# Layer norm ahead of two 16-head attentions: raw rows turned, centred query weights, the deviation multiplied in at the eviction of q

## The chip, the cores and the metric

One Trainium2 chip (trn2), one core of it. The metric is the device time of one execution of the whole program in microseconds; less is better.

## The reference

A chain of four blocks, each an attention and a mixture of experts, over x of 32 sequences of 128 rows with 128 features. Every part takes the layer norm of x and adds its result to x. The change touches the first attention (cross, to a context of 96 features) and the third (masked). What they compute, cut to that:

```python
def _layernorm(x, axis=-1, eps=1e-05):
    m = jnp.mean(x, axis=axis, keepdims=True)
    v = jnp.var(x, axis=axis, keepdims=True)
    return (x - m) / jnp.sqrt(v + eps)

def _L0_xattn_ref(x, y, wq, bq, wk, bk, wv, bv, wo, bo):   # cross, 16 heads of 8
    q, k, v = x @ wq.T + bq, y @ wk.T + bk, y @ wv.T + bv
    ...
    attn = jax.nn.softmax(score, axis=-1)
    ...
    return out @ wo.T + bo

def _L2_xattn_ref(x, y, pad_mask, Wq, Wkv):                # masked, 16 heads of 8
    q = (x @ Wq.T)
    kv = (y @ Wkv.T)
    ...
    attn = jnp.where(pad_mask[:, None, :, None], attn, jnp.float32(-1000000000.0))
    attn = jax.nn.softmax(attn, axis=-1)
    ...

x = x + _L0_xattn_ref(_layernorm(x), ctx_768, ...)
...
x = x + _L2_xattn_ref(_layernorm(x), ctx_768, mask_BxS_bk0, ...)
```

## The kernel before

All of x lies in SBUF for the whole program (tile X, 128 rows by 32 sequences by 128 features). The program is a row of phases, each a function that returns what every engine does in it; each engine runs the phases one after the other, and semaphores hold the engines together. Three phases come from `attention16` (L309): the cross attention (`a0_`, kind "cross"), the masked one (`a2_`, kind "masked") and a causal self attention (`b2_`, kind "self", called causal in the code), which the change leaves as it is. The routing of the expert part that follows runs inside the cross phase (`post`).

An item is one sequence, 32 in a phase. The order of the work is written out by hand: in tick t every engine does, in a fixed order, one step each of several items, step S with lag l for item t - l (`unrolled`, L65; the lags F, L and O stand at L317 to L320). The engines run their instructions strictly in that order, and a step that waits holds up all that stands behind it on its engine.

What happens to one item in the cross and the masked phase, in the names of the code:

- VectorE takes the statistics of its rows (`stats` L262, `aggregate` L270), GpSimd makes the reciprocal deviation rstd (`rsqrt` L277, two small instructions, the second a power), VectorE normalises the rows into h (`norm` L283, the instruction is L288).
- TensorE turns h by a matmul with the identity (`pe_hT` L397, the instruction is L404) into the PSUM bank FR, ScalarE copies it to SBUF as hT (`a_hT` L935, L942), TensorE multiplies hT by the query weights and the turned context by the key and value weights into FR (`pe_qkv` L406, L415 and L416; a matmul of fp32 shows as two).
- VectorE evicts FR (`v_qkv` L594): in the cross phase q and k in one addition of their biases over 256 columns (L603) and v in another (L616); in the masked phase q times the mask column `keep` (L606), k as a copy (L608), v as a copy (L619).
- TensorE turns q and k (`pe_turn`), VectorE spreads k over a masked tile kx (`v_kx` L707, L709), ScalarE copies q (`a_qT` L916, L918), TensorE multiplies the scores (`pe_scores` L452, L463), VectorE takes their maxima in two halves (`v_max` L712, L717).
- VectorE and GpSimd split q and k in high and low parts (`high`, `g_low`), TensorE stacks them (`turn_stack`, L430), ScalarE copies the stacks to qS in four instructions (`a_qS` L926, L932) and to kS; then scores the other way round, exponentials, values, normalisation by the sums, projection, and VectorE's residual (`v_residual` L747, L751).

VectorE's order in a tick (L795 to L821): kx, statistics of a new item, high, the heads' turn, `norm`, first maximum, aggregate, heads, `v_qkv`, residual, second maximum. ScalarE's order (L987 on): qT, qS, hT, the routing's copies, kS, two exponentials. In the cross phase GpSimd adds the output bias to X behind `norm` (`g_bias` L858). SP loads the next context tiles when a projection has ended (L354 to L370).

Of the kernel before, what the change touches and what calls it, by code (L numbers as in the profile page):

```python
# [18 lines left out]
ALU = mybir.AluOpType  # L19
# [3 lines left out]
B, T, D, C = 32, 128, 128, 96  # L23
RING = 4
# [40 lines left out]
def unrolled(last):  # L65

    def tick(t):
        return lambda lag: Item((t - lag) // RING, (t - lag) % RING) if 0 <= t - lag < B else None
    for t in range(B + last):
        yield tick(t)  # L70

def build(nc, a, out):
    ctx = ExitStack()
    with ctx:
# [17 lines left out]
        X = sb("X", [T, GROUPS, RING, D])  # L93
# [3 lines left out]
        w = {}  # L97
# [154 lines left out]
        x_begin, x_rest = sem("x_begin"), sem("x_rest")  # L252
        X_BEGIN = 2

        def stat_stages(at):

            s_st, s_rs, s_h = sem("stats"), sem("rstd"), sem("h")
            s_bn, s_ve, s_hps = sem("bn"), sem("ve"), sem("hps")

            rows_in = X[:].rearrange("t g s d -> t (g s) d")  # L260

            def stats(v, it, hooked=False):  # L262
                if due(it.n - RING + 1):
                    v.wait_ge(s_h, at(s_h, it.n - RING + 1))
                if isinstance(it.n, int) and it.n == X_BEGIN * RING:
                    v.wait_ge(x_rest, 16)
                row = rows_in[:, it.n, :] if hooked else X[:, it.g, it.s, :]
                v.bn_stats(bn[:, it.s, :], row).then_inc(s_bn, 1)

            def aggregate(v, it):  # L270

                if isinstance(it.n, int):
                    v.wait_ge(s_bn, at(s_bn, it.n + 1))
                v.bn_aggr(mv[:, it.s, :], bn[:, it.s, :]).then_inc(s_st, 1)  # L275

            def rsqrt(q, it):  # L277
                q.wait_ge(s_st, at(s_st, it.n + 1))
                q.tensor_tensor(ve[:, it.s, :], mv[:, it.s, 1:2], eps_t[:, 0:1], ALU.add).then_inc(s_ve, 1)  # L279
                q.wait_ge(s_ve, at(s_ve, it.n + 1))  # L280
                q.tensor_tensor(rstd[:, it.s, :], ve[:, it.s, :], neg_half[:, 0:1], ALU.pow).then_inc(s_rs, 1)  # L281

            def norm(v, it, dst):  # L283
                if due(it.n - RING + 1):
                    v.wait_ge(s_hps, at(s_hps, it.n - RING + 1))
                v.wait_ge(s_bn, at(s_bn, following(it, 2)))
                v.wait_ge(s_rs, at(s_rs, it.n + 1))
                v.tensor_scalar(dst, X[:, it.g, it.s, :], mv[:, it.s, 0:1], rstd[:, it.s, :],  # L288
                                ALU.subtract, ALU.mult).then_inc(s_h, 1)
            return stats, aggregate, rsqrt, norm, s_h  # L290

# [16 lines left out]
        def attention16(p, before, kind, post=None):  # L309
# [26 lines left out]
            s_av, s_rec, s_o = sem("av"), sem("rec"), sem("o")  # L336
            s_tv, s_on = sem("values_turned"), sem("values_normed")
            s_out, s_xb, s_done = sem("out"), sem("xb"), sem("done")
            stats, aggregate, rsqrt, norm, s_h = stat_stages(at)
            s_added = sem("yd") if causal else s_done  # L340
            s_fr = sem("fr_read") if causal else s_v
            s_y, s_ms = own("h", "ms")
# [53 lines left out]

            def pe_hT(e, it):  # L397
                issued["hT"] += 1
                e.wait_ge(s_h, at(s_h, it.n + 1))
                before_it = it.n - (L - F) + 1  # L400
                if due(before_it):
                    e.wait_ge(s_kx, at(s_kx, before_it))
                    e.wait_ge(s_qT, at(s_qT, before_it))
                e.transpose(FR[:, 0:T], h[:, it.s, :], ident[:, :]).then_inc(s_hps, 1)  # L404

            def pe_qkv(e, it):  # L406
                issued["qkv"] += 1
                if post:
                    post["pe_read_by_a"](e)
                e.wait_ge(s_hT, at(s_hT, it.n + 1))  # L410
                if causal:
                    m = e.matmul(FR[:, 0:192], hT[:, it.s, :], w[p + "wqkv"][:, :], start=True, stop=True)
                else:
                    e.wait_ge(s_ctx[it.s], at(s_ctx[it.s], 16 * (it.g + 1)))
                    e.matmul(FR[:, 0:D], hT[:, it.s, :], w[p + "wq"][:, :], start=True, stop=True)  # L415
                    m = e.matmul(FR[:, D:3 * D], ctxT[:, it.s, :], w[p + "wkv"][:, :], start=True, stop=True)  # L416
                m.then_inc(s_qkv, 1)
# [106 lines left out]
            def tensor(e):  # L524
# [6 lines left out]
                if causal:  # L531
                    for item in unrolled(last):
# [28 lines left out]
                        if it := item(O):  # L561
                            pe_out(e, it)
                else:
                    for item in unrolled(last):
                        if it := item(L):
                            pe_turn(e, it)
# [27 lines left out]
            def v_qkv(e, it):  # L594
# [2 lines left out]
                if due(it.n - 1):  # L597
                    e.wait_ge(s_turn, at(s_turn, it.n - 1))
                e.wait_ge(s_qkv, at(s_qkv, it.n + 1))
                src = FR[:, 0:2 * D]  # L600
                dst = qk[:, it.s % 2].rearrange("p a h d -> p (a h d)")
                if has_bias:
                    e.tensor_tensor(dst, src, w[p + "bqk"][:, :], ALU.add).then_inc(s_qkf, 1)  # L603
                if masked:

                    e.tensor_scalar(qk[:, it.s % 2, 0].rearrange("p h d -> p (h d)"), FR[:, 0:D],  # L606
                                    keep[:, it.g, it.s:it.s + 1], None, ALU.mult)
                    e.tensor_copy(qk[:, it.s % 2, 1].rearrange("p h d -> p (h d)"), FR[:, D:2 * D])\  # L608
                     .then_inc(s_qkf, 1)
                if due(it.n - RING + 1):  # L610
                    e.wait_ge(s_av, at(s_av, it.n - RING + 1))
# [135 lines left out]
            def v_residual(e, it):  # L747
# [2 lines left out]
                e.wait_ge(s_out, at(s_out, it.n + 1))  # L750
                e.tensor_tensor(X[:, it.g, it.s, :], X[:, it.g, it.s, :], TP[1][:, 0:D], ALU.add).then_inc(s_done, 1)  # L751

            def v_post_rows(e, item):
                if (it := item(O + post["STATS"])) and not causal:
                    e.wait_ge(s_added, at(s_added, it.n + 1))
                post["v_rows"](e, item, O)

            def vector(e):
# [35 lines left out]
                else:  # L794
                    for item in unrolled(last):  # L795
                        if it := item(L):
                            v_kx(e, it)
                        if it := item(0):
                            stats(e, it)
                        if it := item(F + 1):  # L800
                            high(e, it)
                        if it := item(O):
                            v_heads_back(e, it)
                        if it := item(1):
                            norm(e, it, h[:, it.s, :])
                        if post:
                            v_post_rows(e, item)
                        if it := item(L):
# [47 lines left out]
                 .then_inc(s_done, 1)  # L856

            def g_bias(e, it):  # L858
                e.wait_ge(s_h, at(s_h, it.n + 1))
                e.tensor_tensor(X[:, it.g, it.s, :], X[:, it.g, it.s, :], w[p + "bo"][:, :], ALU.add)\  # L860
                 .then_inc(s_xb, 1)

# [96 lines left out]
            def scalar(e):  # L959
# [26 lines left out]
                else:  # L986
                    for item in unrolled(last if post else L + 3):  # L987
# [14 lines left out]
                        if causal and post and (it := item(O + post["STATS"])):  # L1002
                            e.wait_ge(s_added, at(s_added, it.n + 1))
                            post["a_squares"](e, it)
            totals(stats=B, rstd=B, h=B, bn=B, ve=B, hps=B, hT=B, qkv=B, qkf=B * (2 if causal else 1), v=B,
                   hi=B, lo=2 * B, turn=B, kx=B, qT=B, tk=B, kS=B, tq=B, qS=B, s=2 * B, mx=2 * B,
                   st=2 * B, exp=2 * B, av=B, rec=B, values_turned=B, values_normed=2 * B, o=B, out=B, done=B,
                   pad=n_pad)
            if projected and not causal:
                totals(xb=B)  # L1010
            if causal:
                totals(h2=B, ms=4 * B, rope=5 * B, fr_read=B, sum=B, rs3=B, gate=B, eg=B, gt=B, yb=B,
                       yd=B, wo_half=1)
            else:
                totals(**{f"ctx{i}": 16 * GROUPS for i in range(RING)})
# [1809 lines left out]
```

## Time and profile before

| | us |
|---|---|
| median of 3 runs | 1824.63 (1824.45 to 1835.13) |
| the profiled execution | 1831.73 |
| its span | 1829.9 |
| TensorE busy | 1485.4 (81%) |
| VectorE busy | 1305.2 (71%) |
| ScalarE busy | 976.8 (53%) |
| GpSimd busy | 855.1 (47%) |

The profile is of one execution; its span goes from the first to the last instruction. Busy time is summed over all phases, which have different limits. The cross phase's items lie at 13 to about 250 us, the masked phase's at 731 to 969 us.

### The profile page before, as it was taken

How to read it: one execution, taken by the hardware profiler on the slowest of the kernel's cores; microseconds unless marked ns; L12 is line 12 of the kernel's file. 1: busy time of each engine (PE TensorE's matmuls, PEld its weight loads, DVE VectorE, ACT ScalarE, POOL GpSimd, SP SyncE). 2: the span in 40 equal slices, each digit the busy share in tenths (PEclk: the TensorE clock that was granted, in tenths of full speed). 3: DMA queues.
4: the chain of work that ended last, by engine and by line, in shares of the span. 5: the costliest groups of instructions: out<-in, count | busy, mean ns of one | idle time of the engine just before them, and what ended most of it. 6: DMA issues, size and time to landing. Idle time of an engine off the chain costs nothing. (4 is left out here: it accounts for less than half of the span.)

```text
span 1829.9 us, 37634 instructions
## 1 busy us (share of the span) xinstructions
PE 1485.4 (81%) x11614; PEld 1154.5 (63%) x11614; DVE 1305.2 (71%) x4152; ACT 976.8 (53%) x2017; POOL 855.1 (47%) x1432
## 2 busy tenths in 40 slices
PE   5999957967898998888885988888667899999740
PEld 3666637955787777555553555555467799899630
DVE  4899952267877777688875788888556678888622
ACT  2788834546343343577772777888533344444310
POOL 2446653375100000233325687898644555665426
PEclk9999968989899999799985999999879899999965
DMA  6776216611000000000000000000066000000043
GB/s 209 239 258 228 64 39 224 192 51 37 3 1 1 1 1 1 8 9 9 9 3 1 1 1 2 6 7 9 18 192 192 15 14 15 20 21 18 28 137 90
DMA packets 60976, 108.56 MB, mean 59 GB/s; under 512 B 11715, under 2 KB 49748, under 8 KB 59988
## 3 DMA queue, kind: packets, MB, share of 16 engines
q1 hardware_dynamic: 54644, 93.67, 16.1%
q0 software_dynamic: 6144, 12.60, 2.3%
q8 instruction: 92, 1.51, 0.3%
q14 instruction: 96, 0.79, 0.1%
HBM read 89.72 MB, written 52.17 MB: 78 GB/s over the span
## 5 line engine op out<-in xcount | busy, mean ns | idle before, releaser
L717 DVE TENSOR_REDUCE parts<-PS 128x8 fp32r<-128x1024 f32 x192 | 234.5, 1221 | 43.8 <-PE PS L463 39.7
L955 ACT ACTIVATE P<-PS 128x1024 f32<-128x1024 f32 x192 | 198.3, 1033 | 71.2 <-PE PS L478 71.2
L932 ACT CAST qS<-PS 32x512 fp32r<-32x512 f32 x384 | 221.2, 576 | 8.6 <-PE PS L430 5.3
L1806 DVE SCALAR_TENSOR_TENSOR X<-PS,wt,X 128x128 f32 (+1 forms) x480 | 134.6, 344 | 46.1 <-PE PS L1649 39.7
L1938 ACT ACTIVATE P<-PS,w_f_b 128x512 f32<-128x512 f32 x128 | 88.0, 687 | 142.8 <-PE PS L1630 141.0
L1649 PEld LDWEIGHTS PS<-w_f_w,P 128*128 128x128 f32 x1024 | 130.1, 193 | 40.0 <-issue 28.0
L279 POOL TENSOR_TENSOR ve<-mv,eps_t 128x1 f32<-128x1 f32 x160 | 30.4, 190 | 265.4 <-DVE mv L275 264.9
L1649 PE MATMUL PS<-w_f_w,P 128*128 128x128 f32 x1024 | 142.0, 283 | 13.9 <-DVE X L1806 12.3
L430 PE MATMUL PS<-ident_r,parts 128*128 128x128 f32 x768 | 127.2, 295 | 30.7 <-issue 26.4
L478 PE MATMUL PS<-qS,kS 128*128 128x512 f32 x384 | 149.7, 445 | 1.1 <-ACT P L955 0.9
L430 PEld LDWEIGHTS PS<-ident_r,parts 128*128 128x128 f32 x768 | 106.6, 202 | 54.9 <-issue 43.8
L846 POOL TENSOR_TENSOR rrs<-rsq,neg_half 128x20 f32<-128x20 f32 x32 | 113.7, 3552 | 41.4 <-DVE rsq L647 41.3
L494 PE MATMUL PS<-P,vx 128*32 128x128 f32 x3072 | 127.4, 286 | 4.4 <-ACT P L955 4.4
L463 PE MATMUL PS<-kx,qT 32*128 32x512 f32 x384 | 101.5, 524 | 2.2 <-ACT qT L918 2.2
L494 PEld LDWEIGHTS PS<-P,vx 128*32 128x32 f32 x3072 | 74.5, 111 | 38.7 <-issue 26.6
L281 POOL TENSOR_TENSOR rstd<-ve,neg_half 128x1 f32<-128x1 f32 x160 | 89.6, 560 | 12.5
L827 POOL TENSOR_TENSOR parts<-qk,parts 128x128 fp32r<-128x128 f32 x192 | 84.0, 458 | 7.4 <-DVE parts L705 6.4
L1861 POOL TENSOR_TENSOR ve<-mv,eps_t 128x4 f32<-128x4 f32 x8 | 1.6, 200 | 179.0 <-DVE mv L1717 179.0
L478 PEld LDWEIGHTS PS<-qS,kS 128*128 128x128 f32 x384 | 66.3, 200 | 21.7 <-ACT P L955 16.6
L924 ACT CAST kS<-PS 128x512 fp32r<-128x512 f32 x96 | 56.8, 592 | 41.8 <-PE PS L430 41.7
L2460 POOL DMA_INDIRECT hs<-hD,idx x64 | 68.2, 1065 | 13.6 <-issue 11.9
L2577 POOL DMA_INDIRECT G<-hs,idx x64 | 63.3, 990 | 22.9 <-issue 15.4
(303 smaller groups left out, 4299.9 us busy)
## 6 DMA issues: line engine op xcount, KB each, us to landing
P<-in_f_blob SPq DMA_DIRECT2D x12, 578.0 KB, 5.2
Y<-in_f_blob SPq DMA_DIRECT2D x11, 578.0 KB, 5.4
ctxT<-in_ctxT SPq DMA_DIRECT2D x128, 48.0 KB, 1.7
tok<-hs SPq DMA_DIRECT2D x46, 128.0 KB, 3.2
hs<-yo SPq DMA_DIRECT2D x46, 128.0 KB, 3.9
P<-in_f_blob SPq DMA_DIRECT2D x12, 450.0 KB, 4.4
Y<-in_f_blob SPq DMA_DIRECT2D x11, 450.0 KB, 4.5
w_f_w<-in_f_w SPq DMA_DIRECT2D x2, 1024.0 KB, 5.6
```

The lines of the kernel that those rows point to most:

```text
L281: q.tensor_tensor(rstd[:, it.s, :], ve[:, it.s, :], neg_half[:, 0:1], ALU.pow).then_inc(s_rs, 1)
L430: m = e.matmul(TP[which][:, g * T:(g + 1) * T], parts[:, it.s, which, 4 * g:4 * g + 4, :, :].rearrange("p h c d -> p (h c d)"), ident_r[:, ...
L463: m = e.matmul(S_ps[:, i, :], qT[r:r + 32, it.s, :], kx[r:r + 32, it.s % 2, :, :].rearrange("p j t -> p (j t)"), start=not causal, stop=True)
L478: m = e.matmul(ST_ps[:, i, :], kS[:, it.s % 2, g, :], qS[:, it.s % 2, g, :, :].rearrange("p j t -> p (j t)"), start=not causal, stop=True)
L494: m = e.matmul(OB[32 * g:32 * g + 32, pair * T:(pair + 1) * T], vx[:, it.s, 128 * j + 32 * g:128 * j + 32 * g + 32], P[:, it.s % 2, 4 * g ...
L717: e.tensor_reduce(parts[:, it.s, 0, 8 * half:8 * half + 8, 3, 0], S_ps[:, :, :].rearrange("p i (j t) -> p (i j) t", t=T), AXX, ALU.max)\
L846: e.tensor_tensor(rrs[:, :], rsq[:, :], neg_half[:, 0:n_heads], ALU.pow).then_inc(s_rs3, 1)
L932: m = e.copy(qS[r, it.s % 2, :, j, :], TP[0][r, :].rearrange("p (g t) -> p g t", g=4))
L955: e.activation(P[:, it.s % 2, 8 * half:8 * half + 8, :].rearrange("p h t -> p (h t)"), ST_ps[:, :, :].rearrange("p j n -> p (j n)"), ACT.E ...
L1649: m = e.matmul(YP[(n_steps * b + x) % 2][:, s * T:(s + 1) * T], lhs, w2[:, x, t * D:(t + 1) * D], start=(t == 0), stop=(t == tiles - 1))
L1806: m = e.scalar_tensor_tensor(out=X_s, in0=rows, scalar=wt[:, b, s, x:x + 1], in1=X_s, op0=ALU.mult, op1=ALU.add)
L1938: e.activation(gt[:, (x % 2) * tiles + t, :], ZP[i % 4][:, :], ACT.Gelu if kind == "gelu" else ACT.Relu, bias=b1[:, x, t:t + 1]).then_inc( ...
```

## The change

In the cross and the masked phase, the rows are no longer normalised before they are turned. TensorE turns the rows of X themselves. The mean is taken out of the weights: at the start of the phase TensorE multiplies the query weights by a matrix of ones, which gives every row the sum of the columns, and VectorE subtracts a 128th of it from the weights, once (`pe_column_sums`, `v_centre`, new). x times these weights is (x - mean) times the old ones. The factor rstd is multiplied in where VectorE evicts q. `norm` and h are left out in these two phases; the statistics stay. The causal phase and the other attentions keep theirs.

```diff
-        def stat_stages(at):
+        def stat_stages(at, used=None):
...
+            s_used = used or s_h
+
             def stats(v, it, hooked=False):
                 if due(it.n - RING + 1):
-                    v.wait_ge(s_h, at(s_h, it.n - RING + 1))
+                    v.wait_ge(s_used, at(s_used, it.n - RING + 1))
...
-            stats, aggregate, rsqrt, norm, s_h = stat_stages(at)
+            stats, aggregate, rsqrt, norm, s_h = stat_stages(at, None if causal else s_qkf)
+            s_centred = sem("centred")
...
             def pe_hT(e, it):
                 issued["hT"] += 1
-                e.wait_ge(s_h, at(s_h, it.n + 1))
+                if causal:
+                    e.wait_ge(s_h, at(s_h, it.n + 1))
+                elif kind == "cross" and isinstance(it.n, int) and it.n == X_BEGIN * RING:
+                    e.wait_ge(x_rest, 16)
...
-                e.transpose(FR[:, 0:T], h[:, it.s, :], ident[:, :]).then_inc(s_hps, 1)
+                rows = h[:, it.s, :] if causal else X[:, it.g, it.s, :]
+                e.transpose(FR[:, 0:T], rows, ident[:, :]).then_inc(s_hps, 1)
+
+            def pe_column_sums(e):
+                e.matmul(OB[:, 0:D], ones[:, :], w[p + "wq"][:, :], start=True, stop=True).then_inc(s_centred, 1)
...
                     e.wait_ge(s_ctx[it.s], at(s_ctx[it.s], 16 * (it.g + 1)))
+                    if isinstance(it.n, int) and it.n == 0:
+                        e.wait_ge(s_centred, at(s_centred, 2))
                     e.matmul(FR[:, 0:D], hT[:, it.s, :], w[p + "wq"][:, :], start=True, stop=True)
...
                 else:
+                    pe_column_sums(e)
                     for item in unrolled(last):
...
                 e.wait_ge(s_qkv, at(s_qkv, it.n + 1))
-                src = FR[:, 0:2 * D]
-                dst = qk[:, it.s % 2].rearrange("p a h d -> p (a h d)")
+                e.wait_ge(s_rs, at(s_rs, it.n + 1))
+                q, k = (qk[:, it.s % 2, which].rearrange("p h d -> p (h d)") for which in range(2))
                 if has_bias:
-                    e.tensor_tensor(dst, src, w[p + "bqk"][:, :], ALU.add).then_inc(s_qkf, 1)
+                    e.scalar_tensor_tensor(out=q, in0=FR[:, 0:D], scalar=rstd[:, it.s, :], in1=w[p + "bqk"][:, 0:D],
+                                           op0=ALU.mult, op1=ALU.add)
+                    e.tensor_tensor(k, FR[:, D:2 * D], w[p + "bqk"][:, D:2 * D], ALU.add).then_inc(s_qkf, 1)
                 if masked:
 
-                    e.tensor_scalar(qk[:, it.s % 2, 0].rearrange("p h d -> p (h d)"), FR[:, 0:D],
-                                    keep[:, it.g, it.s:it.s + 1], None, ALU.mult)
-                    e.tensor_copy(qk[:, it.s % 2, 1].rearrange("p h d -> p (h d)"), FR[:, D:2 * D])\
+                    e.tensor_scalar(q, FR[:, 0:D], rstd[:, it.s, :], keep[:, it.g, it.s:it.s + 1],
+                                    ALU.mult, ALU.mult)
+                    e.tensor_copy(k, FR[:, D:2 * D])\
                      .then_inc(s_qkf, 1)
...
+            def v_centre(e):
+
+                e.wait_ge(s_centred, at(s_centred, 1))
+                e.scalar_tensor_tensor(out=w[p + "wq"][:, :], in0=OB[:, 0:D], scalar=-1.0 / D, in1=w[p + "wq"][:, :],
+                                       op0=ALU.mult, op1=ALU.add).then_inc(s_centred, 1)
...
                         if it := item(0):
                             stats(e, it)
+                            if isinstance(it.n, int) and it.n == 0:
+                                v_centre(e)
...
-                        if it := item(1):
-                            norm(e, it, h[:, it.s, :])
...
             def g_bias(e, it):
-                e.wait_ge(s_h, at(s_h, it.n + 1))
+                e.wait_ge(s_hps, at(s_hps, it.n + 1))
+                e.wait_ge(s_bn, at(s_bn, it.n + 1))
```

VectorE in the middle of the masked phase, from one eviction of q to the next, with the semaphores that each instruction waits for (and the wait instructions ahead of it). Before:

```order
L606 TENSOR_SCALAR qk<-PS,keep 128x128 [waits qkv,turn,lo]
L608 COPY qk<-PS 128x128
L619 COPY vx<-PS 128x4x4x8 [waits av]
L751 TENSOR_TENSOR X<-X,PS 128x128 [waits out]
L717 TENSOR_REDUCE parts<-PS 128x8 [waits s]
L709 TENSOR_TENSOR kx<-PS,jmask 128x512 [waits turn]
L268 BN_STATS bn<-X 128x6 [waits h]
L705 CAST parts<-qk 128x32x24 [waits qkf,tq]
L745 STREAM_TRANSPOSE oT<-oN 128x128 [waits values_normed,out]
L288 TENSOR_SCALAR h<-X,mv,rstd 128x128 [waits rstd,bn,hps]
L717 TENSOR_REDUCE parts<-PS 128x8 [waits s,tq]
```

The same stretch after (line numbers are 15 higher; L621 is the eviction of q, L732 the maximum):

```order
L621 TENSOR_SCALAR qk<-PS,rstd,keep 128x128 [waits qkv,rstd,turn,lo]
L623 COPY qk<-PS 128x128
L634 COPY vx<-PS 128x4x4x8 [waits av]
L766 TENSOR_TENSOR X<-X,PS 128x128 [waits out]
L732 TENSOR_REDUCE parts<-PS 128x8 [waits s]
L724 TENSOR_TENSOR kx<-PS,jmask 128x512 [waits turn]
L270 BN_STATS bn<-X 128x6 [waits qkf]
L720 CAST parts<-qk 128x32x24 [waits qkf,tq]
L760 STREAM_TRANSPOSE oT<-oN 128x128 [waits values_normed,out]
L732 TENSOR_REDUCE parts<-PS 128x8 [waits s,tq]
```

L288 is gone, nothing took its place, and the eviction of q names rstd as an input and waits for four semaphores instead of three. In the cross phase the eviction of q and k, one row before, is two rows after:

```order
L603 TENSOR_TENSOR qk<-PS,w_a_bqk 128x256 [waits qkv,turn,lo]
L616 TENSOR_TENSOR vx<-PS,w_a_bv 128x4x4x8 [waits av]
L751 TENSOR_TENSOR X<-X,PS 128x128 [waits out,xb]
L717 TENSOR_REDUCE parts<-PS 128x8 [waits s]
L709 TENSOR_TENSOR kx<-PS,jmask 128x512 [waits turn]
```

and after (L616 is now q, L618 k, L631 v):

```order
L616 SCALAR_TENSOR_TENSOR qk<-PS,rstd,w_a_bqk 128x128 [waits qkv,rstd,turn,lo]
L618 TENSOR_TENSOR qk<-PS,w_a_bqk 128x128
L631 TENSOR_TENSOR vx<-PS,w_a_bv 128x4x4x8 [waits av]
L766 TENSOR_TENSOR X<-X,PS 128x128 [waits out,xb]
L732 TENSOR_REDUCE parts<-PS 128x8 [waits s]
L724 TENSOR_TENSOR kx<-PS,jmask 128x512 [waits turn]
```

One instruction more stands between the projection and kx, and the wait for rstd. TensorE at the start of the cross phase, before:

```order
L404 MATMUL PS<-ident,h 128x128 [waits consts_ready,a0_weights,bf_ready,pad,h,x_begin]
L415 MATMUL PS<-w_a_wq,hT 128x128 [waits ctx0,hT]
L416 MATMUL PS<-w_a_wkv,ctxT 128x256
L424 MATMUL PS<-ident,qk 128x128 [waits qkf,v]
L424 MATMUL PS<-ident,qk 128x128
```

and after (L414 is the column sums, L411 the turn of the rows, L427 the projection of q):

```order
L414 MATMUL PS<-w_a_wq,ones 128x128 [waits a0_weights,consts_ready,pad,bf_ready,x_begin]
L411 MATMUL PS<-ident,X 128x128
L427 MATMUL PS<-w_a_wq,hT 128x128 [waits centred,ctx0,hT]
L428 MATMUL PS<-w_a_wkv,ctxT 128x256
L436 MATMUL PS<-ident,qk 128x128 [waits qkf,v]
L436 MATMUL PS<-ident,qk 128x128
```

The turn has lost its wait for h; the column sums stand ahead of it, and the first projection waits until the weights are centred.

## Rows read from the trace of the kernel before

**Rows 1.** Busy time by stage; window, length, busy us and count per engine, clock, DMA.

```profile
80.00:120.00 40.00, 36.52 (x366) 25.86 (x366) 37.16 (x109) 32.25 (x62) 19.18 (x54) 1.00 0.68 223
...
780.00:830.00 50.00, 43.53 (x434) 27.83 (x422) 43.36 (x105) 39.85 (x70) 15.66 (x45) 1.00 0.03 8
```

**Rows 2.** Timeline of one masked item; start, length, engine, line, operation, idle before and releaser.

```profile
836.84 0.35 DVE L606 TENSOR_SCALAR qk<-PS,keep 128x128 f32<-128x128 f32 x1 [0.63 <-POOL parts L827]
837.11 0.28 DVE L608 COPY qk<-PS 128x128 f32<-128x128 f32 x1
...
838.83 0.68 DVE L709 TENSOR_TENSOR kx<-PS,jmask 128x512 fp32r<-128x512 f32 x1
...
839.55 0.27 ACT L918 CAST qT<-PS 128x128 fp32r<-128x128 f32 x1 [0.50 <-DVE kx L709]
...
839.74 2.34 ACT L932 CAST qS<-PS 32x512 fp32r<-32x512 f32 x4
...
840.16 0.50 PE L463 MATMUL PS<-kx,qT 32*128 32x512 f32 x2
840.31 0.31 DVE L288 TENSOR_SCALAR h<-X,mv,rstd 128x128 f32<-128x128 f32 x1
...
840.76 1.23 DVE L717 TENSOR_REDUCE parts<-PS 128x8 fp32r<-128x1024 f32 x1
...
842.11 0.27 ACT L942 COPY hT<-PS 128x128 f32<-128x128 f32 x1
...
842.43 0.49 PE L415 MATMUL PS<-w_a_wq,hT 128*128 128x128 f32 x2 [0.37 <-ACT hT L942]
...
842.75 0.60 PE L416 MATMUL PS<-w_a_wkv,ctxT 128*128 128x256 f32 x2
...
843.49 0.35 DVE L606 TENSOR_SCALAR qk<-PS,keep 128x128 f32<-128x128 f32 x1 [0.63 <-POOL parts L827]
```

**Rows 3.** Timeline of one cross item, the eviction and the projection ahead of it.

```profile
122.36 0.42 DVE L603 TENSOR_TENSOR qk<-PS,w_a_bqk 128x256 f32<-128x256 f32 x1 [0.30 <-PE PS L416]
...
122.70 0.28 DVE L616 TENSOR_TENSOR vx<-PS,w_a_bv 128x128 f32<-128x128 f32 x1
...
128.32 0.60 PE L416 MATMUL PS<-w_a_wkv,ctxT 128*128 128x256 f32 x2
...
129.06 0.42 DVE L603 TENSOR_TENSOR qk<-PS,w_a_bqk 128x256 f32<-128x256 f32 x1
```

**Rows 4.** Single lines of VectorE: count, duration ns least/median/most, first and last start.

```profile
L684 DVE TENSOR_SCALAR h<-Y,rstd x32: 262/264/288, 973.5 to 1270.0; 128x128 f32<-128x128 f32 x32
...
L677 DVE TENSOR_SCALAR Y<-X,mv,rstd x32: 336/337/626, 970.8 to 1262.8; 128x128 f32<-128x128 f32 x32
...
L1116 DVE SCALAR_TENSOR_TENSOR X<-PS,mx,X x32: 350/352/352, 385.7 to 455.2; 128x128 f32<-128x128 f32 x32
```

**Rows 5.** Two separate wait instructions of VectorE's sequencer, the same view.

```profile
L599 DVEq EVENT_SEMAPHORE  x60: 49/50/50, 32.4 to 943.2; - x60
...
L690 DVEq EVENT_SEMAPHORE  x28: 21/21/21, 1072.1 to 1313.2; - x28
```

**Rows 6.** Timeline of the start of the cross phase.

```profile
13.12 0.29 DVE L268 BATCH_NORM_STATS2 bn<-X 128x6 f32<-128x128 f32 x1
...
15.25 0.45 PE L404 MATMUL PS<-ident,h 128*128 128x128 f32 x1 [15.25 <-DVE h L288]
...
17.41 0.79 PE L415 MATMUL PS<-w_a_wq,hT 128*128 128x128 f32 x2 [1.72 <-ACT hT L942]
...
18.00 1.06 PE L416 MATMUL PS<-w_a_wkv,ctxT 128*128 128x256 f32 x2
...
19.09 0.42 DVE L603 TENSOR_TENSOR qk<-PS,w_a_bqk 128x256 f32<-128x256 f32 x1 [3.90 <-PE PS L416]
```

**Rows 7.** Timeline of the start of the masked phase.

```profile
731.25 0.29 DVE L268 BATCH_NORM_STATS2 bn<-X 128x6 f32<-128x128 f32 x1 [1.36 <-issue]
...
733.34 0.45 PE L404 MATMUL PS<-ident,h 128*128 128x128 f32 x1 [4.37 <-DVE h L288]
```

More of the change, by code:

```diff
@@ L1004, in scalar @@
                             post["a_squares"](e, it)
-            totals(stats=B, rstd=B, h=B, bn=B, ve=B, hps=B, hT=B, qkv=B, qkf=B * (2 if causal else 1), v=B,
+            totals(stats=B, rstd=B, bn=B, ve=B, hps=B, hT=B, qkv=B, qkf=B * (2 if causal else 1), v=B,
                    hi=B, lo=2 * B, turn=B, kx=B, qT=B, tk=B, kS=B, tq=B, qS=B, s=2 * B, mx=2 * B,
@@ L1010, in attention16 @@
                 totals(xb=B)
+            if not causal:
+                totals(centred=2)
             if causal:
-                totals(h2=B, ms=4 * B, rope=5 * B, fr_read=B, sum=B, rs3=B, gate=B, eg=B, gt=B, yb=B,
+                totals(h=B, h2=B, ms=4 * B, rope=5 * B, fr_read=B, sum=B, rs3=B, gate=B, eg=B, gt=B, yb=B,
                        yd=B, wo_half=1)
```

## The prediction

> **What bounds the kernel now.** I read the page first, then the busy time by stage, then the timeline of one item in each of the two stages that the change touches, then single lines for prices. The stage view shows VectorE as good as full in the cross stage, 37.16 of 40 us, and 43.36 of 50 us in the masked one, with TensorE close beside it [rows 1]. So a reader could expect that 64 normalisations less on VectorE are time won. The timeline says otherwise. Take one item of the masked stage, from one eviction of q (L606 at 836.84) to the next (843.49), 6.65 us [rows 2]. Follow what each step waits for: from L606 VectorE works without idle until it builds kx at 838.83 (1.99 us: q, k, v, residual, the second maximum); kx ends at 839.51; ScalarE's qT starts at 839.55, its four copies qS at 839.74 and take 2.34, and behind them in ScalarE's queue stands the copy hT at 842.11; TensorE multiplies q at 842.43 and k, v at 842.75, which end at 843.35; L606 starts 0.14 later. That is a ring, v_qkv, kx, qT, qS, hT, pe_qkv, v_qkv, and its length is the period. The normalisation (L288 at 840.31) isn't in it. It stands in a stretch where VectorE has time: the maximum behind it starts at 840.76, when the scores of 840.16 are just there (0.50 us of matmul and the hand-over), and VectorE then idles 0.63 before L606. The turned block is needed on ScalarE only at 842.11, 1.3 us after L288 could have let it go.
>
> The releaser that the row names for L606, GpSimd's parts, is a wait of several semaphores put down to one. I read it as TensorE: 843.35 to 843.49 is 0.14, and in the cross stage the eviction L603 at 129.06 stands the same 0.14 behind the end of L416 (128.32 and 0.60), although there VectorE's row shows no idle [rows 3]. In both stages the q eviction starts when the projection ends, so what counts is what the change does inside the ring.
>
> **The change, part by part.** Prices are start to start, since an instruction's end lies over the next one's beginning: L606 lasts 0.35 and the next starts after 0.27 [rows 2], L603 lasts 0.42 and the next starts after 0.34 [rows 3]. So a slot is the duration less 0.08.
>
> 1. The normalisation goes, 32 times in each stage: 0.31 less 0.08, a slot of 0.23. Outside the ring, so worth nothing while the ring is the longer path; VectorE's idle ahead of the maximum and of L606 grows instead. ScalarE's qS hides it.
>
> 2. Cross eviction. Before: one addition over q and k together, slot 0.34. After: a scalar_tensor_tensor over q and an addition over k. A scalar_tensor_tensor from PSUM with one scalar from memory lasts 0.352 at L1116 [rows 4], slot 0.27; the addition of 128 columns lasts 0.28 at L616, slot 0.20 [rows 3]. Together 0.47, that is 0.13 more per item, in the ring. Nothing covers it: residual, maximum and kx stand behind it on the same engine, and ScalarE waits for kx.
>
> 3. Masked eviction. The same instruction gets a second scalar from memory. One such scalar lasts 0.264 at L684, two last 0.337 at L677 [rows 4], both on SBUF; on PSUM the first one shows the same step (L608 without any 0.28, L606 with one 0.35). So 0.07 more per item; bounds 0 and 0.07.
>
> 4. One more wait. The order shows four semaphores ahead of the eviction where three stood, the late one (qkv) first, so that whatever follows it is paid after the projection's end. Before, the first item has one wait and starts 0.03 after the end of L416 (18.00 and 1.06, then 19.09) [rows 6]; from the third item on there are three and it is 0.14. The difference of 0.11 is one separate wait instruction, which takes 0.05 itself at L599 [rows 5], and 0.06 of handing over. A wait that finds its semaphore reached takes 0.02 at L690 [rows 5]; with the same hand-over a second one costs 0.08. Bounds: 0 (it is swallowed) and 0.11 (the whole price again). I take 0.08, on 30 items of each stage. The rstd that it asks for is long there: GpSimd makes it an item earlier.
>
> The Trainium skill, "VectorE: DVE Perf Modes", section "The DRAIN you can't avoid", holds that semaphores between VectorE instructions cost nothing extra and that instructions alone count. By the rows it is 0.03 against 0.14 for the same eviction, so here a wait does cost. By that rule point 4 would be nothing and the sum 4.8 us smaller, an outcome that stands below as the cheap rival.
>
> 5. The start of each stage. Before, TensorE's first turn waits for statistics, GpSimd's power and the normalisation: it ends at 15.70 in the cross stage and at 733.79 in the masked one, while VectorE was free to begin at 13.12 and at 731.25 [rows 6, 7]. After, TensorE begins there with the column sums, the same matmul as L415 (a pair, 0.79, and the next one may start after 0.59 [rows 6]), and then turns x, 0.45: end at about 14.3 and 732.4. That is 1.4 us won in each stage. The centring (one scalar_tensor_tensor, 0.35) ends at about 0.8 + 0.4 after the begin, before hT is copied, so the copy hides it, and in the cross stage the table load in front of that copy does. The statistics are held up behind it by about 1 us, but rstd is asked for only when the projection ends, 1.65 us after L415. Bounds: 0 and 2 us a stage.
>
> 6. Other waits. The turn no longer waits for h, but the copy behind it waits for qS anyway. The bias on GpSimd now waits for the turn, which comes before GpSimd gets to it. The statistics wait for the eviction three items back. SP's loads of the context go out when the projection ends, as before, and are used four items later. No DMA is added.
>
> **Sum.** Cross: 32 x 0.13 + 30 x 0.08 = 6.6. Masked: 32 x 0.07 + 30 x 0.08 = 4.6. Starts: 2 x 1.4 = 2.8 off. Net 8.4 us slower. On the profiled execution, 1831.73, that is 1840.1; that execution lies 7.1 above the median of the runs, and as both stages have the same items in each, I put the 8.4 on the median: 1833.0, or 0.5%. About 1%, 18 us, is what a measurement here can tell from no change.
>
> **Rivals.** (a) The cheap one: the added wait and the second scalar cost nothing. Then 32 x 0.13 - 2.8 = 1.4 us, 1826.0. For it: the sequencer may run ahead. Against: the 0.03 and 0.14.
>
> (b) Faster: VectorE is the bound after all. Then every item gains its slot of 0.23 less what is added, 0.10 in the cross and 0.16 in the masked stage, 8.3 us, and the starts' 2.8: 1813.5. For it: 37.16 of 40 us. Against: the 0.14 in both stages, and VectorE's idle of 0.63. It decides from the point where the eviction starts later than 0.14 behind the projection in most items of the trace of before.
>
> (c) Much slower: TensorE, which now waits longer in each item, loses its clock. The projection takes 0.92 at full clock (842.43 to 843.35 [rows 2]) and 1.65 at the start of the kernel (17.41 to 19.06 [rows 6]); 0.73 over 64 items is 47 us, and with the 8.4 it is 1880. For it: TensorE's share falls by some 3%. Against: the granted clock is 1.00 in the masked stage with TensorE busy 87%, and the cross stage would come down from 91% only to 88% [rows 1]. It decides if the granted clock in the middle of a stage leaves 1.00.
>
> **How the numbers follow.** The forecast 0.72, (a) 0.20, (b) 0.05, (c) 0.03. The bounds of points 3 to 5 give 32 x 0.13 - 4 = 0.2 at the lowest and 4.2 + 2.2 + 60 x 0.11 = 13.0 at the highest, 1825 to 1838. The runs of before alone differ by 10.7 us, so I add 1 below and 4 above: 1824 to 1842, which holds (a) and leaves out (b) and (c). All but (c) lie within 1%: faster 0.01, slower 0.05 with what chance adds, same 0.94.
>
> **What would show it.** Right: in the middle of each stage the eviction of q starts about 0.22 behind the end of the projection instead of 0.14; the period goes from 6.65 to about 6.80 in the masked stage and from 6.70 to about 6.90 in the cross stage; VectorE's busy time falls while its idle grows; the first projection starts 1.4 us earlier. Wrong: periods that shrink (b), a distance that stays 0.14 (a), or a granted clock under 1.00 in the middle (c).

## The result, and the profile after

The kernel after takes 1836.62 us (median of 20 runs, 1827.65 to 1844.40), the kernel before 1829.23 us (20 runs, 1824.45 to 1836.41). The ratio is 1.0035 with a 95% interval of 1.0023 to 1.0047, so 4 to 9 us more, within the 1% that was forecast. The profiled executions are 1838.34 and 1831.73 us, 6.6 apart, with spans of 1836.5 and 1829.9.

Line numbers shift: v_qkv's eviction of q is now L616 (cross) and L621 (masked), k is L618 and L623, v L631 and L634, kx L724, the maximum L732, qT L940, qS L954, hT L964, the projection L427 and L428, the turn L411, the column sums L414, the centring L771. Busy time by stage of the kernel after, the two stretches of [rows 1]:

```profile
80.00:120.00 40.00, 35.79 (x349) 25.56 (x350) 35.76 (x107) 31.14 (x58) 19.02 (x53) 1.00 0.67 220
780.00:830.00 50.00, 42.67 (x421) 27.46 (x420) 41.55 (x97) 38.15 (x66) 14.66 (x42) 1.00 0.03 9
```

VectorE's busy time falls from 37.16 to 35.76 and from 43.36 to 41.55 us, and the kernel is slower: what went was not on the path. TensorE's granted clock stays at 1.00 in both stretches. Now the timeline of one masked item, to set beside [rows 2]:

```profile
846.93 0.41 DVE L621 TENSOR_SCALAR qk<-PS,rstd,keep 128x128 f32<-128x128 f32 x1 [0.80 <-POOL parts L848]
847.26 0.28 DVE L623 COPY qk<-PS 128x128 f32<-128x128 f32 x1
...
848.98 0.68 DVE L724 TENSOR_TENSOR kx<-PS,jmask 128x512 fp32r<-128x512 f32 x1
...
849.69 0.27 ACT L940 CAST qT<-PS 128x128 fp32r<-128x128 f32 x1 [0.63 <-DVE kx L724]
...
849.89 2.34 ACT L954 CAST qS<-PS 32x512 fp32r<-32x512 f32 x4
...
850.90 1.23 DVE L732 TENSOR_REDUCE parts<-PS 128x8 fp32r<-128x1024 f32 x1 [0.36 <-PE PS L475]
...
852.26 0.27 ACT L964 COPY hT<-PS 128x128 f32<-128x128 f32 x1
...
852.58 0.49 PE L427 MATMUL PS<-w_a_wq,hT 128*128 128x128 f32 x2 [0.48 <-ACT hT L964]
...
852.90 0.60 PE L428 MATMUL PS<-w_a_wkv,ctxT 128*128 128x256 f32 x2
...
853.71 0.41 DVE L621 TENSOR_SCALAR qk<-PS,rstd,keep 128x128 f32<-128x128 f32 x1 [0.81 <-POOL parts L848]
```

Follow the ring again: q's eviction is now 0.41 long and k starts 0.33 behind it instead of 0.27. VectorE idles 0.36 ahead of the maximum, where the normalisation stood, and 0.80 instead of 0.63 ahead of the eviction. The projection ends at 853.50 and the eviction starts at 853.71, 0.21 later where it was 0.14. One cross item, beside [rows 3]:

```profile
128.49 0.60 PE L428 MATMUL PS<-w_a_wkv,ctxT 128*128 128x256 f32 x2
...
128.63 0.55 POOL L283 TENSOR_TENSOR rstd<-ve,neg_half 128x1 f32<-128x1 f32 x1
...
129.29 0.35 DVE L616 SCALAR_TENSOR_TENSOR qk<-PS,rstd,w_a_bqk 128x128 f32<-128x128 f32 x1 [0.36 <-POOL rstd L283]
129.56 0.28 DVE L618 TENSOR_TENSOR qk<-PS,w_a_bqk 128x128 f32<-128x128 f32 x1
129.75 0.28 DVE L631 TENSOR_TENSOR vx<-PS,w_a_bv 128x128 f32<-128x128 f32 x1
```

From q to v is now 0.46 where it was 0.34. The row names GpSimd's rstd as releaser; this would be a trap, since that rstd is the next item's (the second experiment shows that the one asked for is never late). Over all items, taken from the same timeline (median of the 13th to the 30th item's starts of the q eviction): the period is 6.883 us in the cross stage (before 6.694) and 6.780 in the masked one (6.652), 0.189 and 0.128 more. The distance from the projection's end is 0.206 and 0.210 (before 0.137 and 0.140). The separate wait instructions ahead of the eviction, the view of [rows 5]: count, least, median and most ns, first and last start.

```profile
L612 DVEq EVENT_SEMAPHORE  x60: 21/21/21, 31.0 to 948.5; - x60
...
L613 DVEq EVENT_SEMAPHORE  x64: 21/50/50, 15.5 to 948.6; - x64
```

There are now two (for qkv, L612, and for rstd, L613), where L599 stood alone. How long such an instruction lasts doesn't tell what it costs: the fourth experiment comes back to it. Last the start of the cross stage, beside [rows 6]:

```profile
13.21 0.77 PE L414 MATMUL PS<-w_a_wq,ones 128*128 128x128 f32 x2 [13.21 <-DVE region L2733]
13.77 0.42 PE L411 MATMUL PS<-ident,X 128*128 128x128 f32 x1
...
15.91 0.80 PE L427 MATMUL PS<-w_a_wq,hT 128*128 128x128 f32 x2 [1.72 <-ACT hT L964]
...
16.50 1.06 PE L428 MATMUL PS<-w_a_wkv,ctxT 128*128 128x256 f32 x2
17.60 0.35 DVE L616 SCALAR_TENSOR_TENSOR qk<-PS,rstd,w_a_bqk 128x128 f32<-128x128 f32 x1 [2.81 <-PE PS L428]
```

The first turn ends at 14.19, the first eviction starts at 17.60 instead of 19.09: 1.49 us won. In the masked stage, counted from the end of the memset of the pads (733.59 after, 731.16 before), the first eviction starts 3.20 us behind it instead of 4.74: 1.54 won.

**Where the 6.6 us of the profiled executions are.** From the first to the 32nd eviction the cross stage takes 214.94 us (before 210.57), the masked one 211.86 (207.37): 4.37 and 4.49 more. The two starts take 1.49 and 1.54 off. That is 5.8 of the 6.6.

### The profile page after: what moved, and what is told of

Its sections match the earlier page's. It is cut to its first block and busy times, and to the rows that moved or that the text cites. A ratio compares the mean times of both kernels' runs of the same rounds, so it can differ in the third digit from the quotient of the medians.

```text
span 1836.5 us, 37644 instructions
## 1 busy us (share of the span) xinstructions
PE 1486.8 (81%) x11618; PEld 1154.8 (63%) x11618; DVE 1294.8 (71%) x4122; ACT 977.2 (53%) x2017; POOL 854.5 (47%) x1432
## 5 line engine op out<-in xcount | busy, mean ns | idle before, releaser
L732 DVE TENSOR_REDUCE parts<-PS 128x8 fp32r<-128x1024 f32 x192 | 234.3, 1220 | 53.8 <-PE PS L475 53.3
L954 ACT CAST qS<-PS 32x512 fp32r<-32x512 f32 x384 | 221.2, 576 | 8.8 <-PE PS L442 5.4
L1673 PE MATMUL PS<-w_f_w,P 128*128 128x128 f32 x1024 | 142.1, 283 | 13.8 <-DVE X L1830 12.0
```

Of the source, the lines that this page charges most:

```text
L732: e.tensor_reduce(parts[:, it.s, 0, 8 * half:8 * half + 8, 3, 0], S_ps[:, :, :].rearrange("p i (j t) -> p (i j) t", t=T), AXX, ALU.max)\
L954: m = e.copy(qS[r, it.s % 2, :, j, :], TP[0][r, :].rearrange("p (g t) -> p g t", g=4))
L1673: m = e.matmul(YP[(n_steps * b + x) % 2][:, s * T:(s + 1) * T], lhs, w2[:, x, t * D:(t + 1) * D], start=(t == 0), stop=(t == tiles - 1))
```

## The experiments

Two theories stood against each other for the period. Mine: a ring through ScalarE in which the new instructions and the wait lie and the normalisation doesn't. The rival: VectorE is the bound, and something else eats the gain. For the start, whether what is won at the first item lasts. "Period" and "distance" are medians as above, cross stage first.

**e1: the normalisation put back** into the kernel after, at its old place on VectorE; nothing reads what it writes, and GpSimd's bias waits for it as before.

```diff
+                        if it := item(1):
+                            norm(e, it, h[:, it.s, :])
```

> The changed kernel with the old normalisation put back on VectorE in its old place, 32 times in each of the two stages; its result h is read by nobody. Ring theory (the eviction of q waits for the projection, and the normalisation stands outside that ring): the period stays at 6.88 us in the cross and 6.78 us in the masked stage, the eviction still starts 0.21 behind the projection, span 1836.5 within 3 us. Rival (VectorE's work sets the period): each period grows by a slot of 0.23 us, to 7.11 and 7.01, span some 15 us longer.

Measured (one run): periods 6.884 and 6.778, the same as without it; 1839.90 us, with the kernel before at 1829.96 beside it. The timeline of a masked item of e1:

```profile
848.72 0.31 DVE L290 TENSOR_SCALAR h<-X,mv,rstd 128x128 f32<-128x128 f32 x1
...
849.17 1.23 DVE L732 TENSOR_REDUCE parts<-PS 128x8 fp32r<-128x1024 f32 x1
...
851.15 0.60 PE L428 MATMUL PS<-w_a_wkv,ctxT 128*128 128x256 f32 x2
...
851.96 0.41 DVE L621 TENSOR_SCALAR qk<-PS,rstd,keep 128x128 f32<-128x128 f32 x1 [0.79 <-POOL parts L850]
```

The normalisation fills just the idle ahead of the maximum, and the 0.79 ahead of the eviction stays. It is worth nothing in either stage; the VectorE rival falls for these two kernels.

**e2: the wait for rstd taken out of v_qkv** and put ahead of the first maximum, where VectorE has time.

```diff
-                e.wait_ge(s_rs, at(s_rs, it.n + 1))
...
+                        if it := item(F):
+                            e.wait_ge(s_rs, at(s_rs, it.n + 1))
```

> The changed kernel with the wait for rstd taken from the eviction and put in front of the first maximum of the same tick, on the same engine; the eviction is left with three waits. Price of a separate wait: the eviction starts 0.14 behind the projection instead of 0.21, periods 6.81 (cross) and 6.71 (masked), about 4 us off the span. Rival (the profile's releaser is right, and it is rstd from GpSimd that comes last): VectorE now stands in front of the maximum until rstd is there, the distance and the periods don't shrink. Rival (the added work alone made the loss): periods stay at 6.88 and 6.78.

Measured (one run): periods 6.817 and 6.714, distances 0.136 and 0.141, 1832.74 against 1829.96. So the wait costs 0.066 in each item, all of it in the distance, and rstd is not late even when asked for earlier. A masked item of e2, to set beside the 0.21 above (851.89 to 852.02):

```profile
851.29 0.60 PE L428 MATMUL PS<-w_a_wkv,ctxT 128*128 128x256 f32 x2
...
852.02 0.41 DVE L620 TENSOR_SCALAR qk<-PS,rstd,keep 128x128 f32<-128x128 f32 x1 [0.73 <-POOL parts L849]
```

**e5: the old count of evictions, with the four waits.** This kernel leaves out the multiplication by rstd in the cross stage and the one by the mask in the masked stage.

```diff
-                    e.scalar_tensor_tensor(out=q, in0=FR[:, 0:D], scalar=rstd[:, it.s, :], in1=w[p + "bqk"][:, 0:D],
-                                           op0=ALU.mult, op1=ALU.add)
-                    e.tensor_tensor(k, FR[:, D:2 * D], w[p + "bqk"][:, D:2 * D], ALU.add).then_inc(s_qkf, 1)
+                    e.tensor_tensor(qk[:, it.s % 2].rearrange("p a h d -> p (a h d)"), FR[:, 0:2 * D],
+                                    w[p + "bqk"][:, :], ALU.add).then_inc(s_qkf, 1)
...
-                    e.tensor_scalar(q, FR[:, 0:D], rstd[:, it.s, :], keep[:, it.g, it.s:it.s + 1],
-                                    ALU.mult, ALU.mult)
+                    e.tensor_scalar(q, FR[:, 0:D], rstd[:, it.s, :], None, ALU.mult)
```

> The changed kernel with the old instructions at the eviction: in the cross stage one addition over q and k, which leaves the reciprocal deviation out; in the masked stage one scalar instead of two, which leaves the mask out. All four waits stay. Slot theory: the periods shrink by what the instructions had added, 0.12 in the cross stage (to 6.76) and 0.06 to 0.07 in the masked one (to 6.72), and the distance from the projection to the eviction stays 0.21. Rival (waits alone made the loss): periods stay at 6.88 and 6.78.

Measured (one run): periods 6.762 and 6.720, distances unchanged at 0.205 and 0.208, 1831.83 against 1829.96. So the instructions cost 0.121 in a cross item and 0.060 in a masked one. With e2's 0.066 the parts make 0.187 and 0.126 of the measured 0.189 and 0.128: nothing is left over.

```diff
             def v_qkv(e, it):
+                e.wait_ge(s_qkv, at(s_qkv, it.n + 1))
                 if due(2 * (it.n - 1)):
...
-                e.wait_ge(s_qkv, at(s_qkv, it.n + 1))
```

> The changed kernel with the same four waits at the eviction in another order: the late one (the projection's) is carried by the eviction itself, the three others stand ahead of it and find their semaphores reached. Theory (what is paid behind the late semaphore is the separate wait instructions): the eviction starts 0.04 behind the projection instead of 0.21, periods 6.72 (cross) and 6.61 (masked); over 30 items of each stage 10 us less, ratio to the kernel before 0.998. Rival (each wait costs wherever it stands, or VectorE is the bound once the ring is shorter): periods above 6.80 and 6.70, ratio above 1.000.

> The kernel before, with the order of the waits at the eviction changed in the same way and nothing else. Ring theory: distance 0.04 instead of 0.14, periods 6.59 (cross) and 6.55 (masked), 6 us less, ratio 0.9967. Rival (in the cross stage VectorE, which still has the normalisation, is as long as the ring and becomes the bound): the masked period 6.55 all the same, the cross period no lower than 6.65, 3 to 4 us less, ratio 0.998.

Measured: e3 1826.48 us (12 runs, the kernel before 1830.63 in 35), ratio 0.9975 [0.9959, 0.9991], periods 6.718 and 6.608, distances 0.039 and 0.040. e4 1826.03 us (12 runs), ratio 0.9970 [0.9952, 0.9988], periods 6.633 and 6.551. A masked item of e3:

```profile
850.92 0.60 PE L428 MATMUL PS<-w_a_wkv,ctxT 128*128 128x256 f32 x2
...
851.56 0.41 DVE L621 TENSOR_SCALAR qk<-PS,rstd,keep 128x128 f32<-128x128 f32 x1 [0.62 <-PE PS L428]
```

The distance is 0.04 with four semaphores as with three: the waits that are met beforehand cost nothing. The length of the wait instructions doesn't show this. In e4, L599 starts well ahead of the projection's end (28.7 us at the first item that has it, whose eviction stands at 32.32) and costs nothing, and it lasts 0.05 as it did before:

```profile
L599 DVEq EVENT_SEMAPHORE  x60: 49/50/50, 28.7 to 939.1; - x60
```

Moving one line gives back the change's loss and makes the kernel after faster than before. But e4 has the same gain without the change, and its period is shorter by 0.085 and 0.057. The masked 0.057 is the second scalar. In the cross stage it is less than the 0.121 of the instructions, because e4 gained only 0.061 of the 0.10 that its distance lost there: VectorE becomes the bound in some items. From the eviction at 128.52 to the one at 135.17 its timeline shows no idle at all, and items like it take 6.63 to 6.67, where the others take 6.59 to 6.60. The eviction still starts 0.03 to 0.04 behind the projection in them (0.07 in one). VectorE's lateness comes into the ring by way of GpSimd, which then splits off the low parts later, so that their stack on TensorE and ScalarE's qS come later too. Two items of e4, the first of 6.67 us, the second of 6.59:

```profile
135.17 0.42 DVE L603 TENSOR_TENSOR qk<-PS,w_a_bqk 128x256 f32<-128x256 f32 x1
135.91 0.86 POOL L827 TENSOR_TENSOR parts<-qk,parts 128x128 fp32r<-128x128 f32 x2
...
137.75 0.27 ACT L918 CAST qT<-PS 128x128 fp32r<-128x128 f32 x1 [0.20 <-DVE kx L709]
138.03 2.35 ACT L932 CAST qS<-PS 32x512 fp32r<-32x512 f32 x4
...
141.84 0.42 DVE L603 TENSOR_TENSOR qk<-PS,w_a_bqk 128x256 f32<-128x256 f32 x1
142.47 0.86 POOL L827 TENSOR_TENSOR parts<-qk,parts 128x128 fp32r<-128x128 f32 x2
...
144.43 0.27 ACT L918 CAST qT<-PS 128x128 fp32r<-128x128 f32 x1 [0.15 <-DVE kx L709]
144.62 2.34 ACT L932 CAST qS<-PS 32x512 fp32r<-32x512 f32 x4
```

GpSimd's low parts start 0.74 behind the eviction instead of 0.63, and qS starts 0.28 behind qT instead of 0.19. So the VectorE rival does come in where the ring is a tenth of a microsecond shorter, and the kernel before already has five such items in its cross stage (6.72 to 6.77 against 6.69, some 0.2 us together).

**e8 and e7: the start alone.** e8 is the kernel before, but the first item of each stage is turned raw, with centred weights and rstd in its eviction; all other items are normalised as before. e7 is e8 with e4's order of waits.

```diff
+                raw = not causal and it.n == 0
+                rows = X[:, it.g, it.s, :] if raw else h[:, it.s, :]
+                e.transpose(FR[:, 0:T], rows, ident[:, :]).then_inc(s_hps, 1)
...
-                        if it := item(1):
+                        if (it := item(1)) and it.n:
```

> The kernel before with the change for the first item of each stage alone: raw rows turned, weights centred, rstd at the eviction; every later item is normalised as before (centred weights give a normalised row the same q). Theory: the starts gain what they gained in the change, first eviction 1.5 us earlier in the cross stage, and nothing is lost later, periods 6.69 and 6.65: 3 us less, ratio 0.9984. Rival (the gain of the start is given back while the pipeline fills, as the fourth or fifth item waits for something that comes at a fixed time): the sixth eviction of the cross stage stands where it stood, 55.8 us, and the ratio is 1.000.

> The two together on the kernel before: the late wait on the eviction itself and the change for the first item alone. If both theories hold, their gains add: 6 + 3 = 9 us less than before, ratio 0.995; if VectorE bounds the cross stage, 6 to 7 us less, ratio 0.9965. Rival (they don't add): no better than the better one of the two alone.

Measured: e8 1832.44 us (12 runs), ratio 1.0002 [0.9985, 1.0020]; e7 1827.38 us (12 runs), ratio 0.9975 [0.9960, 0.9991], no better than e4. The periods are those of before and of e4, and the first evictions come 1.5 and 1.9 us earlier in e8, as expected; in the total that gain isn't seen. The interval of e8 goes from 2.7 us less to 3.7 us more and so just leaves out the 3.0 less that were expected. The reason to look at is what follows the first item. Of the masked stage, the 8th eviction comes 52.46 us behind the memset in before, 52.32 in e8 and in after, 54.28 in e3, 55.19 in e4 and 55.37 in e7: 3 us of scatter, which is more than the start brings. It goes with TensorE's clock, which rises 27.9 us behind the memset in before, 31.2 and 29.2 in e8 and after, 37.9, 37.4 and 41.2 in e3, e4 and e7. Each figure is of one traced execution, so whether the time of the rise belongs to the kernel or to the execution isn't shown. While the granted clock is 0.50 (1.2 GHz), the second and third item take 7.5 to 7.8 us from eviction to eviction, where later items take 6.4 to 6.8. The fourth takes 9.5 when the clock rises after its end (e3, e4, e7), and 6.9, 7.6 and 8.5 where the rise falls inside it, the sooner the shorter (before, after, e8). The stage view of after and of e3 at the masked start:

```profile
745.00:760.00 15.00, 12.32 (x39) 7.65 (x39) 8.52 (x18) 7.71 (x16) 3.16 (x8) 0.50 0.03 7
760.00:775.00 15.00, 13.57 (x121) 9.02 (x119) 11.50 (x26) 11.38 (x19) 4.18 (x12) 0.91 0.03 8
```
```profile
745.00:760.00 15.00, 13.17 (x57) 8.83 (x57) 8.11 (x18) 7.74 (x15) 3.14 (x8) 0.50 0.03 8
760.00:775.00 15.00, 14.40 (x99) 9.40 (x95) 10.26 (x23) 9.41 (x16) 4.21 (x12) 0.70 0.02 7
```

Granted clock 0.91 against 0.70 in the same stretch, and VectorE does 26 instructions against 23.

**e9 and e10: TensorE kept busy through the start.** e9 is e3, e10 is e4, each with unread matmuls (256 columns, into a free part of PSUM) in TensorE's waits of the first four items of both stages.

```diff
+            def keep_busy(e, n):
+                for _ in range(n):
+                    e.matmul(OB[:, 128:384], ident_r[:, :], causal_q[:, 0:256], start=True, stop=True)
...
+                            keep_busy(e, ((6 if has_bias else 1), 1, 6, 6)[it.n] if it.n < 4 else 0)
```

(and four more behind the first item's turn and projection)

> The changed kernel with the late wait on the eviction, and with matmuls that nobody reads put into TensorE's waits during the first four items of both stages. Theory (the start's gain is there, but when TensorE's clock rises decides how long the pipeline takes to fill, and that scatters by more than the gain): the clock rises sooner after the phase's begin than in the nine traces so far (28 to 41 us in the masked stage), the eighth eviction of the masked stage stands at 49 to 51 us behind the memset that ends the phase's wait instead of 52.3 to 55.4, and at 64 us in the cross stage; the run is faster than its twin without these matmuls by 2 to 6 us, ratio 0.995. Rival (the fill is bound by something else than TensorE's clock): the eighth eviction stays at 52 to 55 us.

> The same matmuls in the kernel before with the late wait on the eviction, whose start still waits for statistics and normalisation. Theory: the clock rises as soon as in its twin with raw rows, and the difference that remains at the eighth eviction is the start's gain alone, 1.5 us in each stage (50.5 to 52.5 in the masked stage, 65.5 in the cross stage). Rival (the start's gain is lost in the fill whatever the clock does): no difference at the eighth eviction.

Measured: e9 1814.71 us (6 runs, the kernel before 1829.59 in 11), ratio 0.9923 [0.9900, 0.9945]; e10 1818.34 us (6 runs), ratio 0.9935 [0.9919, 0.9950]. Periods as in e3 and e4. The stage view of e9, then of e10, at the masked start:

```profile
724.00:739.00 15.00, 12.09 (x53) 8.52 (x53) 9.12 (x23) 4.04 (x10) 4.84 (x14) 0.77 0.02 7
739.00:754.00 15.00, 13.10 (x92) 9.13 (x90) 11.26 (x24) 9.77 (x18) 3.66 (x10) 0.89 0.04 11
```
```profile
724.00:739.00 15.00, 10.68 (x36) 7.74 (x36) 7.93 (x22) 1.06 (x4) 4.23 (x10) 0.58 0.03 7
739.00:754.00 15.00, 13.29 (x73) 9.53 (x72) 9.80 (x22) 9.06 (x18) 3.15 (x8) 0.74 0.03 8
```

The clock is up sooner. In e9, 739 us is 14.7 us behind the memset, and the granted clock of the next 15 us is 0.89; in e3, 745 us is 13.8 behind it, and it is 0.50. The 8th eviction comes at 62.27 us in the cross stage of e9 (e3 69.86) and 47.69 behind the memset in the masked one (54.28): 14.2 us together. The total fell by 11.8 from e3 to e9, or 9.5 by the ratios to the kernel before that ran beside each. Both the evictions and the total moved further than expected. So the fill of these stages (the time until the evictions come at an even pace) is set for the most part by TensorE's clock. e9 beats both kernels; how much of it is the change is not settled: the 8th eviction comes 1.95 and 3.3 us sooner in e9 than in e10, its periods are longer by 0.08 and 0.06, and the intervals of the two ratios overlap. Against what was expected, the clock did not rise as soon in e10 as in e9 (0.58 against 0.77 in the first 15 us of the masked stage), so the difference at the 8th eviction isn't the start's alone.

## Why the prediction came out as it did

**The ring (right).** The periods, the idle of VectorE and e1 all say that the normalisation was outside it. The margin was thinner in the cross stage than the prediction makes it: its row showed no idle there, and e4 shows that 0.06 us less in the ring is, on the median, all that VectorE leaves.

**Points 2 and 3, the evictions (right).** 0.13 and 0.07 were forecast; e5 measured 0.121 and 0.060.

**Point 4, the wait (right in kind, a little large, its working in part luck).** 0.08 was forecast, e2 measured 0.066. The forecast of a distance of 0.22 became 0.206 and 0.210. The working took 0.05 for a wait that is late, 0.02 for one that is met, and 0.06 of handing over. The runs don't bear that split out: in e4 L599 is met and lasts 0.05, and in after the late L612 lasts 0.02 and the met L613 0.05. What they show is the step in the distance alone. The reading that what follows qkv in the list of waits is paid was right for rstd; turn and lo, which the list also names behind it, stand ahead of it in the code. The Trainium skill, "VectorE: DVE Perf Modes", section "The DRAIN you can't avoid", reports a chain of VectorE copies in which the semaphores cost nothing extra. In this case the trace disagrees where the wait becomes an instruction behind one that is late (0.07 here), and agrees where it stands ahead of it (e3: 0.04 with three or four semaphores). The Trainium skill, "Advanced Engine Details and Errata", section "Network/Comms", gives 50 to 100 ns for a sequencer's reading of a semaphore. The two steps, 0.10 from e4 to before and 0.07 from before to after, lie in that range; that such a reading is what they consist of isn't shown.

**Point 5, the start (right at the first item, not shown in the total).** 1.4 us a stage was forecast, 1.49 and 1.54 measured at the first eviction. That they reach the end was taken for granted, and this is the weak step: what lies between is a fill set for the most part by TensorE's clock, and it varies by more than that. In the cross stage of after it helped (the fifth item's L427 takes 0.49 where the same matmul, L415, takes 0.80 before; with a period 0.189 longer, the 31 items from first to last eviction should take 5.9 us more and take 4.4). In e8's total it can't be told from no change, and the interval leaves out the whole of it.

**The sum.** By the measured terms: cross 32 x 0.121 + 30 x 0.066 = 5.9, masked 32 x 0.060 + 30 x 0.066 = 3.9, starts 3.0 off, 6.8 us. Measured 0.0035 x 1829.2 = 6.4, with an interval of 4.2 to 8.6. Without the starts it would be 9.8, above the interval, while e8 doesn't show their 3.0 in the total: the two don't fit together, and whether the starts' gain reaches the end stays open. So that 6.8 comes out so near to 6.4 is in part luck. The forecast of 8.4 had the terms of the items 1.4 too large and the starts 0.2 too small, and put the sum on the median of three runs, 1824.63, where 20 runs give 1829.23; the 1833.0 is 3.6 below the measured 1836.6 because the base was 4.6 too low and the sum 1.0 larger than the 7.4 between the medians.

**The rivals.** (a) would have kept the distance at 0.14: it fell. (b) fell for this change, but for a few items of the cross stage, and is what comes next if the ring gets shorter (e4). (c) fell for the middle of the stages, where the clock is 1.00; but the clock does decide at their starts, in before as in after.

## What to carry to other kernels

Work taken off an engine that is 93% busy was worth nothing here, and will be worth nothing while the period is a ring through other engines; what counts is each start-to-start slot and each wait on the ring, so follow one item around it before adding up busy time. Of several waits ahead of an instruction, let the instruction itself carry the one that is met last: here moving one line was worth 0.06 to 0.17 us an item, where the change cost 0.13 to 0.19. And a gain at the start of a stage must be followed past the first items before it is put into a sum.

## What the runs showed that was not expected

- The price of separate waits adds up, alike in both stages: from the projection's end to the eviction's start it is 0.04 us where the eviction carries the late wait itself, 0.14 where the late wait is an instruction of its own, and 0.21 with a second such instruction behind it. Wait instructions that are met beforehand add nothing, though they last as long.
- Unread matmuls in TensorE's waits at the starts of two stages took 8 to 12 us off the whole kernel (e10 against e4, e9 against e3; 6 to 10 by the ratios to the kernel before), and the higher clock came sooner with them.
- The share of clock in a stretch of the cross start reads 1.00 also where the matmuls are slow, so there their durations tell: the pair at L427 takes 0.80 at 15.91 us and 0.49 in the middle of the stage.
- The fill of the masked stage, from the first to the eighth eviction, went from 44.9 us (e9) through 47.7 (before) to 52.3 (e7). The 20 runs of before differ by 12.0 us among themselves; that the fills make this scatter is likely by their size, but wasn't shown.
